# A local-attention transformer on one core: token shift of the layer norm moved from TensorE to DMAs, its application from VectorE to ScalarE

## The chip, the cores and the metric

The kernel runs on one of the eight cores of a Trainium2 chip. A core has five engines, each with an instruction queue of its own that it works through in order: TensorE (PE in the profile; its weight loads are listed as PEld), VectorE (DVE), ScalarE (ACT), GpSimd (POOL) and SyncE (SP), which here does nothing but issue DMAs. An engine waits for another on semaphores. The metric is the device time of one execution in microseconds; before the change it is 1879.1, the median of three runs (1877.21 to 1880.45).

## The reference

The input x is 16 sequences of 128 tokens with 128 features. First comes one cross attention with 16 heads of 8 features, gated by a tanh and added to x. Then, on the layer norm of that, six layers of the following, all in float32, whose result is gated and added:

```python
def shift_tokens(t):                      # second half of the features: one token later
    a, s = jnp.split(t, 2, -1)
    s = jnp.pad(s, ((0, 0), (1, 0), (0, 0)))[:, :-1]
    return jnp.concatenate([a, s], -1)

for i in range(DEPTH):                    # DEPTH = 6
    x = attn_layer(shift_tokens(x), Wqkv[i], q_scale[i], k_scale[i], Wo[i]) + x
    x = ffn_layer(shift_tokens(x), ln_g[i], ln_b[i], W1[i], b1[i], W2[i], b2[i]) + x
```

The attention layer projects to q, k, v of 16 heads with 64 features, normalises q and k per head, multiplies by rotary tables, and lets each window of 32 tokens look at itself and the window before it. The feed-forward layer takes the layer norm of the shifted tokens, (x - mean) / sqrt(var + 1e-5) * g + b, a gated GELU of width 341 and a second product. It is this layer norm, of the shifted tokens after attention, that the change moves.

## The kernel before

A sequence is one tile of 128 tokens on the partitions by 128 features. The whole state z (16 sequences) and the normalised state xn stay in on-chip memory. The program has the cross attention first (to about 225 us), then six layers. A layer is 16 **slots**, one per sequence, and a **tail** that runs the feed-forward on four groups of four sequences, with the first sequence of the next layer woven in.

A slot T works on three sequences at once, each at another point: of sequence T+1 the six projections of 512 columns (two for q, two for k, two for v: each is three matmuls, high and low parts), their squares (ScalarE, `square_chunk`), the rotary products with cosine and sine (VectorE, `times_cos`, `times_sin`), the norms (ScalarE, `norms`), sum and scaling (GpSimd, `add_rotated`, `scale_rotated`) and the transposes of the four q and k chunks (`qk_transpose`, copied out by `qk_out`); of T the scores, in two halves of eight heads (`scores`, `mask`, `row_maxima`, `center`, `exps`), and the first half of the values; of T-1 the second half of the values, the transposes of the attention output (`att_transpose`, `att_out`) and the output projection (`out_project`). The four chunks and two halves are numbered from 0.

The layer norm of a sequence is done in the second slot after its own. VectorE adds the output projection to z (`add_out`). TensorE shifts the second half of the features by a matmul with a shift matrix (`shift_state`) into the bank `y_ps`. VectorE copies that out into `xs`, takes statistics of both halves and their mean and variance (`ln_stats`, `ln_variance`). ScalarE makes the reciprocal root as exp(-0.5 ln(var + eps)) (`ln_std`). VectorE normalises both halves into xn (`ln_apply`). For the last two sequences this happens in the tail.

Nothing schedules the work: each engine's queue is written out by hand, in functions called `slot`, one per engine. `layer_slots` calls them: the first two and the last two slots of a layer are written out, the twelve between run as a hardware loop over pairs, so that each buffer's number (parity) is fixed in the code. Each semaphore counts the sequences (or chunks, or halves) done, and a wait names the count that it needs. SyncE's queue holds, per slot, four DMAs that lay the values out for the window products (`move_v`, after the second `v_out`), and in the tail the reloads of the weights. The bank `tr_ps` is shared by the transposes of q and k and by the transpose of the next sequence's tokens (`x_transpose`, made of the copy `z_stage` that VectorE's `stage` writes, and copied out by ScalarE's four copies in `x_out`).

## Time and profile before

| | |
|---|---|
| median of 3 runs | 1879.1 us (1877.21 to 1880.45) |
| the profiled execution's own time | 1882.15 us |
| its span, first to last instruction | 1880.4 us |
| mean granted clock of TensorE | 0.988 of full speed |
| TensorE busy | 1735.8 us, 92% |
| VectorE busy | 1622.8 us, 86% |
| ScalarE busy | 1379.9 us, 73% |
| GpSimd busy | 1329.8 us, 71% |

The profile lists every instruction with start, duration, source line and the tiles that it writes and reads (written `out<-in`). Idle time of an engine before an instruction stands in brackets with what ended it. Busy times are averages over stages with different limits, so the rows further down look at single stages: the slots, at 14.3 us each, and the tail of a layer. An engine in the rows is named by its short name, and L1343 is line 1343 of the kernel before.

### The profile page before, as it was taken

The numbers are of one execution on the slowest core, as the hardware profiler recorded it, in microseconds if no ns is written. First come the engines' busy times: TensorE is split into PE (matmuls) and PEld (weight loads), VectorE is DVE, ScalarE is ACT, GpSimd is POOL, SyncE is SP. The second block draws the span as 40 slices with busy tenths as digits, with TensorE's granted clock in tenths as the row PEclk, the third lists the DMA queues.
The fourth block names the chain that finished last, engine by engine and source line by source line (L and its number), as shares of the span: only waits on it lengthen the run. The fifth ranks groups of instructions, "written<-read, shape, count | busy, mean of one in ns | idle before, by whom it ended". The sixth has DMA issues, their size and how long they took to land.

```text
span 1880.4 us, 85094 instructions
## 1 busy us (share of the span) xinstructions
PE 1735.8 (92%) x33584; PEld 1367.0 (73%) x33584; DVE 1622.8 (86%) x3868; ACT 1379.9 (73%) x3701; POOL 1329.8 (71%) x1226
## 2 busy tenths in 40 slices
PE   5999789999999998899998999998899998899997
PEld 3455467777777887787786778787787877777776
DVE  5788789999599998699996799996799995899995
ACT  3788668777677876678786677776677776677775
POOL 3555578788388887588885678884788883788882
PEclk9899899999999999999999999999999999999999
DMA  5000011111121111211111211110211110211111
GB/s 132 6 6 4 19 60 36 45 34 36 33 72 35 34 45 25 68 49 34 34 37 33 69 36 43 37 35 24 80 37 34 39 42 24 70 40 40 34 36 49
DMA packets 59088, 77.47 MB, mean 41 GB/s; under 512 B 16608, under 2 KB 31674, under 8 KB 57914
## 3 DMA queue, kind: packets, MB, share of 16 engines
q1 hardware_dynamic: 58938, 75.36, 15.2%
q8 instruction: 108, 1.77, 0.4%
q14 instruction: 42, 0.34, 0.1%
HBM read 22.63 MB, written 1.05 MB: 13 GB/s over the span
## 4 chain that ended last, share of the span: by engine, by line
PE 46%; DVE 28%; issue 13%; ACT 7%; POOL 5%; DVEq 1%; SPq 1%; DMA 0%; ACTq 0%; POOLq 0%
DVE by_sin L1088 8%; PE y_ps L524 8%; DVE by_cos L1088 7%; PE tr_ps L465 5%; PE proj_ps L455 5%; DVE sumsq L1100 5%; PE s_ps L476 5%; PE pv_ps L506 4%; PE s_ps L698 3%; ACT square L817 3%; PE proj_ps L457 3%; PE proj_ps L456 3%; POOL p_sb L1534 2%; PE proj_ps L684 2%; DVE z_stage L1294 1%
## 5 line engine op out<-in xcount | busy, mean ns | idle before, releaser
L1510 POOL TENSOR_TENSOR qk<-by_cos,by_sin 128x512 f32<-128x512 f32 x388 | 497.3, 1282 | 196.5 <-DVE by_sin L1088 196.4
L1517 POOL TENSOR_TENSOR qk<-qk,inv_norm 128x512 f32<-128x512 f32 x388 | 404.7, 1044 | 72.8 <-ACT inv_norm L823 59.6
L1088 DVE TENSOR_TENSOR by_cos<-proj_ps,tab 128x512 f32<-128x512 f32 x364 | 246.4, 677 | 43.2 <-ACT square L817 41.9
L455 PE MATMUL proj_ps<-w_hi,x_hi 128*128 128x512 f32 x546 | 261.0, 478 | 20.7 <-DVE by_sin L1088 18.3
L817 ACT ACTIVATE square<-proj_ps 128x512 f32<-128x512 f32 x364 | 216.8, 596 | 65.3 <-PE proj_ps L457 56.3
L1100 DVE TENSOR_REDUCE sumsq<-square 128x8 f32<-128x512 f32 x388 | 257.9, 665 | 0.0
L465 PE MATMUL tr_ps<-ident,qk 128*128 128x128 f32 x1544 | 239.8, 278 | 18.3 <-ACT x_hi L811 10.5
L1088 DVE TENSOR_TENSOR by_sin<-proj_ps,tab 128x512 f32<-128x512 f32 x364 | 247.0, 679 | 0.0
L1523 POOL TENSOR_TENSOR s_sb<-s_sb,row_max 128x512 f32<-128x512 f32 x192 | 207.2, 1079 | 42.5 <-DVE row_max L1119 41.0
L829 ACT ACTIVATE k_T<-tr_ps 128x512 f32<-128x512 f32 x193 | 115.4, 598 | 157.0 <-PE tr_ps L465 157.0
L465 PEld LDWEIGHTS tr_ps<-ident,qk 128*128 128x128 f32 x1544 | 177.5, 145 | 63.8 <-POOL qk L1517 46.6
L456 PE MATMUL proj_ps<-w_lo,x_hi 128*128 128x512 f32 x546 | 217.9, 399 | 1.0 <-issue 1.0
L457 PE MATMUL proj_ps<-w_hi,x_lo 128*128 128x512 f32 x546 | 218.2, 400 | 0.0
L476 PE MATMUL s_ps<-k_T,q_T 64*32 64x64 f32 x12288 | 165.9, 224 | 29.6 <-issue 10.5
L524 PE MATMUL y_ps<-wo,att_T 128*128 128x128 f32 x1536 | 188.9, 276 | 0.0
L476 PEld LDWEIGHTS s_ps<-k_T,q_T 64*32 64x32 f32 x12288 | 137.1, 105 | 61.9 <-issue 60.4
L524 PEld LDWEIGHTS y_ps<-wo,att_T 128*128 128x128 f32 x1536 | 179.7, 192 | 1.9
L455 PEld LDWEIGHTS proj_ps<-w_hi,x_hi 128*128 128x128 f32 x546 | 103.8, 190 | 83.3 <-DVE by_sin L1088 61.7
L506 PE MATMUL pv_ps<-arena,p_T 64*32 64x65 f32 x7680 | 163.2, 225 | 0.0
L506 PE MATMUL pv_ps<-v,p_T 64*32 64x65 f32 x4608 | 153.1, 224 | 0.2 <-issue 0.2
L851 ACT ACTIVATE att_T<-y_ps 128x512 f32<-128x512 f32 x192 | 114.9, 598 | 51.9 <-PE y_ps L516 51.9
L506 PEld LDWEIGHTS pv_ps<-v,p_T 64*32 64x32 f32 x4608 | 121.4, 105 | 31.5 <-issue 31.0
(173 smaller groups left out, 4167.6 us busy)
## 6 DMA issues: line engine op xcount, KB each, us to landing
arena<-v SPq DMA_DIRECT2D x388, 130.0 KB
w_raw<-in_L_ffn_Wqkv SPq DMA_DIRECT2D x7, 1536.0 KB, 6.6
wo<-in_L_ffn_Wo SPq DMA_DIRECT2D x7, 512.0 KB, 4.0
w_raw<-in_L_ffn_W SPq DMA_DIRECT2D x7, 341.0 KB, 6.0
c_in<-in_ctx SPq DMA_DIRECT2D x16, 64.0 KB, 1.8
xn<-in_fside_BxS SPq DMA_DIRECT2D x1, 1024.0 KB, 6.7
out<-z SPq DMA_DIRECT2D x4, 256.0 KB, 3.1
w<-in_L_ffn_W SPq DMA_DIRECT2D x12, 64.0 KB
```

What stands on the lines that cost most here:

```text
L455: pe.matmul(ps[:], x_hi[:], w_hi[:, col], start=True, stop=False)
L456: pe.matmul(ps[:], x_hi[:], w_lo[:, col], start=False, stop=False)
L457: pe.matmul(ps[:], x_lo[:], w_hi[:, col], start=False, stop=True).then_inc(proj_full, 1)
L465: mm = pe.transpose(tr_ps[:, 128 * j:128 * j + 128], qk[:, c, 128 * j:128 * j + 128], ident[:])
L476: mm = pe.matmul(s_ps[toks, slot_of(r, w), 64 * a:64 * a + 64], q_T[par][feat, PAIRS * h + a, toks], k_T[par][feat, PAIRS * h + a, keys_of ...
L506: mm = pe.matmul(pv2_ps[toks, r, (DH + 1) * a:(DH + 1) * (a + 1)], p_T[keys, h, a, toks], src[keys, PAIRS * h + a, :], start=True, stop=True)
L524: mm = pe.matmul(y_ps[:, 0:D], att_T[:, c, :], wo[:, c, :], start=(c == 0), stop=(c == 7))
L817: act.activation(square[:, c % 2, :], ps[QK_AT[c] % 2][:], ACT.Square).then_inc(squared, 1)
L1088: return dve.tensor_tensor(dst[:, c % 2, :].rearrange("p (h d) -> p h d", d=DH), ps, tb, ALU.mult)
L1100: dve.tensor_reduce(sumsq[:, c, :, 0], square[:, c % 2, :].rearrange("p (h d) -> p h d", d=DH), AX, ALU.add).then_inc(summed, 1)
L1510: pool.tensor_tensor(heads(qk[:, c, :]), heads(by_cos[:, c % 2, :]), heads(by_sin[:, c % 2, :])[:, :, ::-1, :], ALU.add).then_inc(qk_added, 1)
L1517: pool.tensor_tensor(ap, ap, inv_norm[:, c, :].unsqueeze(2).to_broadcast([128, 8, DH]), ALU.mult).then_inc(qk_ready, 1)
```

## The change

The shift is made by two DMAs that write a shifted copy of a sequence, `zs`: the first half of the features as they are, the second half one partition further (row 0 stays zero). One statistic of 128 columns is taken of the copy. The mean is subtracted and the scaling applied by ScalarE, in two steps (`ln_center` gives mean - x, so that the gain g changes its sign once at the start). All of this runs in the third slot after the sequence's own, one later than the residual addition. The third and fourth slots of a layer are now written out too (`layer_slots`), since a sequence three slots back exists only from the fourth slot on. SyncE's queue gets the shift between the moves of v and is written out for a layer. The orders of all four computing engines change. The core of the diff:

```diff
@@ layer_slots
             slot(T0, 0, 0, first=True, behind=0)
             slot(T0 + 1, 1, 1, behind=1)
-            with eng_fori(0, (NB - 4) // 2) as pair:
-                n = pair * 2 + 2
+            slot(T0 + 2, 2, 0, behind=2)
+            slot(T0 + 3, 3, 1)
+            with eng_fori(0, (NB - 6) // 2) as pair:
+                n = pair * 2 + 4
@@ SyncE
+            def shift_z(T, n, par):
+                sp.wait_ge(z_attn, T + 1)
+                sp.wait_ge(xn_ready, T - 1)
+                sp.dma_start(zs[1:128, par:par + 1, D // 2:D], z[0:127, n:n + 1, D // 2:D]).then_inc(z_shifted[par], 16)
+                sp.dma_start(zs[:, par:par + 1, 0:D // 2], z[:, n:n + 1, 0:D // 2]).then_inc(z_shifted[par], 16)
...
-                with sp.Fori(1, NB // 2) as pair:
-                    move_v(L * NB + pair * 2, 0)
-                    move_v(L * NB + pair * 2 + 1, 1)
+                move_v(L * NB + 2, 0)
+                for n in range(NB - 2):
+                    shift_z(L * NB + n, n, n % 2)
+                    if n < NB - 3:
+                        move_v(L * NB + n + 3, (n + 1) % 2)
+                shift_z(L * NB + NB - 2, NB - 2, 0)
                 sp.wait_ge(y_full, L * NB + NB)
...
+                shift_z(L * NB + NB - 1, NB - 1, 1)
@@ TensorE
-            def shift_state(T, src):
-                pe.wait_ge(z_attn, T + 1)
-                pe.matmul(y_ps[:, 0:D // 2], shift[:], src, start=True, stop=True).then_inc(sh_full, 1)
@@ ScalarE
+            def ln_center(T, par):
+                act.wait_ge(xn_ready, T - 1)
+                act.activation(zc[:, par], zs[:, par], ACT.Identity, scale=-1.0, bias=mean_var[:, par, 0:1]).then_inc(zc_ready, 1)
+
+            def ln_apply(T, n, par):
+                act.wait_ge(rstd_ready, T + 1)
+                act.wait_ge(zc_ready, T - NB + 1)
+                act.activation(tile_of(xn, n), zc[:, par], ACT.Copy, scale=rstd[:, par:par + 1]).then_inc(xn_ready, 1)
...
                 act.preload_act_table_set("natural_log_exp_and_others")
                 ln_std(T - 2, 0)
                 ln_std(T - 1, 1)
+                ln_center(T - 2, 0)
+                ln_center(T - 1, 1)
+                ln_apply(T - 2, n - 2, 0)
+                ln_apply(T - 1, n - 1, 1)
                 act.preload_act_table_set("gelu_and_others")
@@ VectorE
-                def ln_stats(T, n, par):
-                    dve.wait_ge(sh_full, T + 1)
-                    dve.tensor_copy(xs[:, par], y_ps[:, 0:D // 2]).then_inc(xs_ready, 1)
-                    dve.bn_stats(stats[:, par, 0], tile_of(z, n, 0, D // 2))
-                    dve.wait_ge(xs_ready, T + 1)
-                    dve.bn_stats(stats[:, par, 1], xs[:, par]).then_inc(stat_done, 1)
+                def ln_stats(T, par):
+                    dve.wait_ge(z_shifted[par], (T - par) * 16 + (32 - 16 * NB))
+                    dve.bn_stats(stats[:, par], zs[:, par]).then_inc(stat_done, 1)
...
-                def ln_apply(T, n, par):
-                    dve.wait_ge(rstd_ready, T + 1)
-                    for lo, src in ((0, tile_of(z, n, 0, D // 2)), (D // 2, xs[:, par])):
-                        last = dve.scalar_tensor_tensor(tile_of(xn, n, lo, lo + D // 2), src, mean_var[:, par, 0:1],
-                                                        rstd[:, par:par + 1].to_broadcast([128, D // 2]), ALU.subtract, ALU.mult)
-                    last.then_inc(xn_ready, 1)
@@ GpSimd, last slot of a layer
                     center(T, 0)
                     w_rest(0, L * 3 + 1)
-                    w_rest(1, L * 3 + 2)
                     center(T, 1)
+                    w_rest(1, L * 3 + 2)
```

The first place where the order counts is TensorE's queue in the middle of a looped slot: the fifth and sixth projections (the rows `proj_ps`, three matmuls each) and the transposition of chunk 1 (`tr_ps<-ident,qk`). Before:

```order
L450 REGISTER_ALU
L455 MATMUL proj_ps<-w_hi,x_hi 128x512 [waits v_ready]
L456 MATMUL proj_ps<-w_lo,x_hi 128x512
L457 MATMUL proj_ps<-w_hi,x_lo 128x512
L452 REGISTER_ALU
L455 MATMUL proj_ps<-w_hi,x_hi 128x512 [waits rotated]
L456 MATMUL proj_ps<-w_lo,x_hi 128x512
L457 MATMUL proj_ps<-w_hi,x_lo 128x512
L465 MATMUL tr_ps<-ident,qk 128x128 [waits tr_evac,qk_ready]
L465 MATMUL tr_ps<-ident,qk 128x128 x3
```

and now, at the same place:

```order
L463 REGISTER_ALU
L468 MATMUL proj_ps<-w_hi,x_hi 128x512 [waits v_ready]
L469 MATMUL proj_ps<-w_lo,x_hi 128x512
L470 MATMUL proj_ps<-w_hi,x_lo 128x512
L478 MATMUL tr_ps<-ident,qk 128x128 [waits tr_evac,qk_ready]
L478 MATMUL tr_ps<-ident,qk 128x128 x3
L465 REGISTER_ALU
L468 MATMUL proj_ps<-w_hi,x_hi 128x512 [waits rotated]
L469 MATMUL proj_ps<-w_lo,x_hi 128x512
L470 MATMUL proj_ps<-w_hi,x_lo 128x512
```

The transposition has moved ahead of the sixth projection; each still waits for its own operand (`rotated` is the sine product, `qk_ready` the scaled chunk).

The second place is VectorE's queue between the second row maxima (`row_max`) and the last rotation of a looped slot. Before:

```order
L1119 TENSOR_REDUCE row_max<-s_sb 128x8 [waits masked]
L1105 TENSOR_REDUCE sumsq_min<-sumsq 128x8 [waits summed]
L1358 REGISTER_ALU [waits rstd_ready]
L1358 SCALAR_TENSOR_TENSOR xn<-z,mean_var,rstd 128x64
L1358 ISA
L1358 SCALAR_TENSOR_TENSOR xn<-xs,mean_var,rstd 128x64
L1127 RECIPROCAL inv_sum<-pv_ps 128x8 [waits pv_full]
L1091 REGISTER_ALU
L1088 TENSOR_TENSOR by_cos<-proj_ps,tab 128x512 [waits qk_added,squared]
```

and now:

```order
L1146 TENSOR_REDUCE row_max<-s_sb 128x8 [waits masked]
L1320 REGISTER_ALU [waits z_ready]
L1321 ISA [waits zt_full]
L1321 TENSOR_SCALAR z_stage<-z 128x128
L1132 TENSOR_REDUCE sumsq_min<-sumsq 128x8 [waits summed]
L1118 REGISTER_ALU
L1115 TENSOR_TENSOR by_cos<-proj_ps,tab 128x512 [waits qk_added,squared]
L1154 RECIPROCAL inv_sum<-pv_ps 128x8 [waits pv_full]
L1115 TENSOR_TENSOR by_sin<-proj_ps,tab 128x512
```

The two normalisations (`xn`) are gone, the staging copy of the next sequence (`z_stage`) has come down to this place from before the third rotation, ahead of the clamp (`sumsq_min`), and the reciprocal of the sums now stands between the last rotation's two products.

The third place is ScalarE's queue from the key copy (`k_T`) of a looped slot on. Before:

```order
L829 ACTIVATE k_T<-tr_ps 128x512 [waits tr_full]
L820 REGISTER_ALU
L821 ACTIVATE log_sq<-sumsq_min 128x8 [waits norm_ready]
L823 ACTIVATE inv_norm<-log_sq 128x8 [waits inv_log]
L815 REGISTER_ALU
L817 ACTIVATE square<-proj_ps 128x512 [waits summed,proj_full]
L806 REGISTER_ALU
L810 ACTIVATE x_all<-tr_ps 64x128 [waits zt_full]
L811 ACTIVATE x_all<-tr_ps 64x127
L810 ACTIVATE x_hi<-tr_ps 64x128
L811 ACTIVATE x_hi<-tr_ps 64x127
L837 REGISTER_ALU
```

and now, from the key copy again:

```order
L836 ACTIVATE k_T<-tr_ps 128x512 [waits tr_full]
L822 REGISTER_ALU
L824 ACTIVATE square<-proj_ps 128x512 [waits summed,proj_full]
L827 REGISTER_ALU
L828 ACTIVATE log_sq<-sumsq_min 128x8 [waits norm_ready]
L830 ACTIVATE inv_norm<-log_sq 128x8 [waits inv_log]
L867 REGISTER_ALU
L868 ACTIVATE zc<-zs,mean_var 128x128 [waits xn_ready]
L813 REGISTER_ALU
L817 ACTIVATE x_all<-tr_ps 64x128 [waits zt_full]
L818 ACTIVATE x_all<-tr_ps 64x127
L817 ACTIVATE x_hi<-tr_ps 64x128
```

The fourth square, before behind the third norm (`log_sq`, `inv_norm`), is now ahead of it, and the centring (`zc`) stands ahead of the copies of the token transpose. Behind those follow now the copy of v and the scaling (`xn`), and then the exponentials, which before came right behind the copies.

## Rows read from the trace of the kernel before

**Rows 1.** The page's chain that ended last: share of the span by engine.

```profile
PE 46%; DVE 28%; issue 13%; ACT 7%; POOL 5%; DVEq 1%; SPq 1%; DMA 0%; ACTq 0%; POOLq 0%
```

**Rows 2.** Window sums, five stretches of layer 3: busy us per engine, then means.

```profile
sum 71.50, PE 69.90 PEld 57.09 DVE 70.43 ACT 56.79 POOL 58.77; mean PE 13.98 PEld 11.42 DVE 14.09 ACT 11.36 POOL 11.75
```

**Rows 3.** Instructions of one line, 813-985.5 us: ns min/median/max, first and last start us.

```profile
L1343 DVE TENSOR_TENSOR z<-z,y_ps x13: 270/273/289, 813.5 to 985.1; 128x128 f32 x12, 128x128 f32<-128x128 f32 x1
```

**Rows 4.** Timeline, TensorE, one slot: start us, duration us, line, operation, tiles, [idle].

```profile
887.00 0.33 PE L529 MATMUL y_ps<-z,shift 128*128 x2
887.16 0.39 PE L465 MATMUL tr_ps<-ident,qk 128*128 128x128 f32 x2
...
887.70 0.25 PE L506 MATMUL pv_ps<-v,p_T 64*32 64x65 f32 x2
...
888.65 0.85 PE L476 MATMUL s_ps<-k_T,q_T 64*32 64x64 f32 x64
...
889.84 0.48 PE L455 MATMUL proj_ps<-w_hi,x_hi 128*128 128x512 f32 x1
...
890.63 0.39 PE L455 MATMUL proj_ps<-w_hi,x_hi 128*128 128x512 f32 x1
...
892.74 0.48 PE L455 MATMUL proj_ps<-w_hi,x_hi 128*128 128x512 f32 x1
...
893.87 0.50 PE L455 MATMUL proj_ps<-w_hi,x_hi 128*128 128x512 f32 x1 [0.18 <-DVE by_sin L1088]
...
895.20 0.25 PE L506 MATMUL pv_ps<-v,p_T 64*32 64x65 f32 x2
...
895.99 0.33 PE L439 MATMUL tr_ps<-ident,z_stage 128*128 128x128 f32 x1
```

**Rows 5.** Groups by line, VectorE, 870-941.5 us: count, busy us, mean ns, idle.

```profile
L1358 DVE SCALAR_TENSOR_TENSOR xn<-xs,mean_var,rstd 128x64 f32 x5 | 5.3, 1061 | 0.0
L1294 DVE TENSOR_SCALAR z_stage<-z 128x128 f32 x5 | 4.3, 861 | 0.0
L1343 DVE TENSOR_TENSOR z<-z,y_ps 128x128 f32 x5 | 1.4, 281 | 0.0
L1358 DVE SCALAR_TENSOR_TENSOR xn<-z,mean_var,rstd 128x64 f32 x5 | 1.3, 270 | 0.0
L1348 DVE BATCH_NORM_STATS2 stats<-z 128x6 f32 x5 | 1.1, 218 | 0.0
L1347 DVE COPY xs<-y_ps 128x64 f32<-128x64 f32 x5 | 1.1, 215 | 0.0
```

**Rows 6.** Timeline of ScalarE in the second half of one slot.

```profile
895.31 0.60 ACT L829 ACTIVATE k_T<-tr_ps 128x512 f32<-128x512 f32 x1 [0.97 <-PE tr_ps L465]
...
897.50 0.27 ACT L811 ACTIVATE x_hi<-tr_ps 64x127 fp32r<-64x127 f32 x1
897.80 0.63 ACT L839 ACTIVATE p_sb<-s_sb 128x512 f32<-128x512 f32 x1
```

**Rows 7.** Waits of the whole span: us in total, times, longest us.

```profile
PE s_ps L476 <- issue: 10.5, 11, 2.0
```

**Rows 8.** Timeline of the end of layer 2, four engines.

```profile
738.99 1.28 POOL L1626 TENSOR_TENSOR f_lo<-f_all,f_hi 128x512 fp32r<-128x512 f32 x1
740.11 0.41 PE L492 MATMUL pv_ps<-ident,p_sb 128*128 128x128 f32 x2 [1.11 <-DVE att L1131]
...
753.46 0.39 SPq L395 DMA_DIRECT2D wo<-in_L_ffn_Wo  x1
...
756.87 0.23 DVE L1294 TENSOR_SCALAR z_stage<-z 128x128 f32<-128x128 f32 x1
...
765.19 0.69 DVE L1088 TENSOR_TENSOR by_cos<-pv_ps,tab 128x512 f32<-128x512 f32 x1 [1.43 <-ACT square L817]
765.79 0.68 DVE L1088 TENSOR_TENSOR by_sin<-pv_ps,tab 128x512 f32<-128x512 f32 x1
```

**Rows 9.** DMA issues: KB each, median us from issue to landing.

```profile
wo<-in_L_ffn_Wo SPq DMA_DIRECT2D x7, 512.0 KB, 4.0
```

More of the change, by code:

```diff
@@ L72, in build @@
         ident = sb("ident", [128, 128])
-        shift = sb("shift", [128, 128])
         band = sb("band", [128, 2 * WINDOW])
@@ L1593, in _, with slot @@
             for L in range(1, LAYERS + 1):
-                def slot(T, n, par, first=False, behind=2, front_on=True, last_front=False):
+                def slot(T, n, par, first=False, behind=3, front_on=True, last_front=False):
                     if first:
```

157 lines of the change are left out of this document (82 added, 75 removed).

## The prediction

> **What bounds the kernel now.** I read the chain first [rows 1]: it runs 46% on TensorE and 28% on VectorE, so two engines bound the kernel in turns, and busy shares of the span don't say what it is worth to unload one of them. That is read from the stage in which both are full: the slots, 96 of them, 16 in each of six layers. The window sums come next [rows 2]: in five stretches of 14.3 us in layer 3 VectorE is busy 14.09 us each, TensorE 13.98, ScalarE 11.36, GpSimd 11.75. The length of a slot is the distance between residual additions, one per slot [rows 3]: 13 of them from 813.5 to 985.1 us, (985.1 - 813.5)/12 = 14.30 us.
>
> TensorE's 13.98 is less firm than it looks, because ends of matmuls overlap; the distance from one start to the next tells more. The timeline of one slot on TensorE [rows 4] shows three places that the change touches. The fifth projection starts at 892.74 and the sixth at 893.87, 1.13 us later, where the third and fourth stand 0.79 apart (889.84, 890.63): 0.34 us are lost waiting for VectorE's product with the sine. The first values (887.70 to 888.65) take 0.95 where the second (895.20 to 895.99) take 0.79: 0.16 us of waiting. And the shift matmul takes 0.16 (887.00 to 887.16). Without the three, TensorE's slot is 14.30 - 0.66 = 13.64 us. That is the new floor: unloading VectorE brings no more than this until TensorE's own work shrinks.
>
> **VectorE, per slot.** Removed are two normalisations (1.061 + 0.270), the copy of the shifted half (0.215) and two statistics of 64 columns (0.218 each): 1.98 us [rows 5]. Added is one statistic of 128 columns. No row shows that form; it lies between one of 64 (0.22) and two (0.44), and I take 0.28, as the 128-wide addition takes 0.281. That is 1.70 of busy time; but an instruction starts some 0.09 us before the former ends (765.19 + 0.69 against 765.79 [rows 8]), and with four instructions fewer about 0.3 of it is such overlap. So VectorE falls by 1.4 us, to 12.7. The staging copy, which stays, takes 0.86 in a slot and 0.23 in the tail, where GpSimd rests [rows 5, 8]; where it now stands, behind the second row maximum, it may cost either.
>
> **ScalarE, per slot.** It gains a centring and a scaling of 128x128. Bounds: 0.27 for a copy of 64x127, 0.63 for the exponential of 128x512 [rows 6]. I take 0.30 each, near the small copy, whose width is the same: 11.36 + 0.60 = 11.96 us, inside 13.64. Both stand in the second half of the slot, where ScalarE had no idle time behind the key copy of 895.31. What makes room is the 0.97 us that it waits just ahead of that copy [rows 6]: the transposition of the second chunk now comes before the sixth projection, some 0.8 us earlier, so that this wait should shrink by about what the two instructions cost.
>
> **Walking the new slot**, from TensorE's start, with the distances above and the order of the change: the scores end at 0.86, the first projection at 1.75, its square at 2.5, and from 2.6 VectorE runs rotation after rotation with one wait of about 0.25 for the third square. The sine product of chunk 2 is ready at 9.3, and the sixth projection, now behind a transposition, wants it at 9.5: the 0.34 us go. The first values find their operand copied, since ScalarE's copy now waits for nothing between. Two new waits show: the staged copy is ready at 10.8 to 11.3 and its transposition due at 11.05 (0 to 0.3 us); and the last transposition waits until ScalarE has taken the token transpose out of the bank, four copies of 0.27 behind the third norm and the centring (0 to 0.4). The walk gives 13.6 to 14.0, and I take 13.7. VectorE's round, 12.7 and some 0.7 of waits, is then 13.4: nearly as long, so there is little in reserve.
>
> **The sum**, against the profiled execution's own 1882.15 us (span 1880.4, and 1.75 around it); the median of the three runs shown is 1879.1, 3.05 less.
> - 72 full slots (the third to the fourteenth of each layer): 72 x (14.30 - 13.70) = 43 us.
> - The first, second and fifteenth slots of each layer lack parts of this work, but have waits of the same kind; 18 at half the gain, 0.3: 5 us.
> - Code: two slots more are written out per layer (the third and fourth; the loop over pairs runs 5 times instead of 6). At the scores TensorE waited 10.5 us for nothing that the profile shows, 11 times and up to 2.0 us [rows 7]. Laid on the 36 slots that run for the first time (four written out and one pair of the loop in each of six layers), that is 0.29 each; 12 more cost 3.5 us. The bounds are nought, if those waits have another cause, and 12 x 2.0 = 24.
> - The tail of a layer: 0 (bounds 1.5 us either way, 9 in all), below.
> 43 + 5 - 3.5 = 44.5 us: 1837.6 for the profiled execution, 1834.6 on the median; I say 1834.
>
> By the Trainium skill (Runtime: NRT & Kernel Launch, Instruction fetch mechanics) code streams in blocks whose boundaries are mostly hidden, and a taken branch is what stalls. By that rule the charge for code would be nought, and the sum 1831; the row names no cause, and no run here shows it yet.
>
> **The tail.** At 740.11 TensorE waits 1.11 us for VectorE, which has two normalisations to do before; they go. Little is won by it, since the first matmul of the feed-forward wants the remainder that GpSimd makes from 738.99 to 740.27, and the new order leaves the same GpSimd work ahead of it [rows 8]. Later ScalarE must do two centrings and two scalings between two table loads: 4 x 0.3 = 1.2 us later for the square that VectorE waits for already (1.43 us before 765.19) [rows 8]. Against this stand the shift matmuls that are gone and some 0.7 us by which VectorE's first gate comes earlier. For the last sequence the shift is issued on SyncE behind the reload of the output weights, which is issued at 753.46 and takes 4.0 us to land [rows 8, 9]: its statistics can start at 757.5 or later, where the stage before them is done at 757.1. In the slots the same DMAs have a whole slot to land, and every move of v on SyncE stays in its place ahead of the values that ask for it.
>
> By the Trainium skill (DMA: Bandwidth & Descriptors, Specifications) pieces under 512 B don't reach line rate, and these are 256 B a row. By that rule the shift may land late in the tail: if it took as long again as the 512 KB, 4.0 us, six tails would cost 24 us and the sum be 1858; no row shows such a transfer's landing.
>
> **Rivals.**
> - No wait is left (0.17): 13.64 us in full slots, 0.6 in the 18 others, 1 us a layer in the tail: 48 + 11 + 6 - 3.5 = 61 us, 1818.
> - The chain only moves (0.18): the last transposition waits for ScalarE's copies, or VectorE for squares, and slots settle at 14.05: 72 x 0.25 - 3.5 = 14.5 us, 1865. For it: the clamp of chunk 2 now stands behind the staged copy, and norms, centring and copies queue behind that clamp. A shift that lands late in the tail would come out about here too.
> - No change (0.04): slots stay within 0.05 us, since TensorE alone bounds them; against it stands TensorE's named wait for VectorE.
> - Slower (0.09): ScalarE becomes the bound. Its idle time, 14.30 - 11.36 = 2.94 us a slot, is spread over waits for results of the same slot. If these stay and 0.60 comes on top, a slot takes 14.9; at half, 14.6, which is 72 x 0.3 + 3.5 = 25 us: 1904. It decides from the point where less than 0.6 of the 2.94 is used up; the exponentials and the query copy behind the scaling are then late. Against it: the 0.97 wait moves.
> My forecast has 0.52.
>
> **How the numbers follow.** The forecast's own range, with slots of 13.6 to 13.9, is 1820 to 1850. The range for 8 in 10 takes in most of the first two rivals: 1808 to 1867. About 0.2%, 3.8 us, is what a measurement here tells from no change. Faster: 0.52 + 0.17 + 0.18 = 0.87; same 0.04; slower 0.09.
>
> **What would show it.** Right: residual additions 13.6 to 13.9 us apart; no normalisation on VectorE, and its busy time near 12.7 a slot; the sixth projection right behind the second chunk's transposition, with no wait for the sine product; ScalarE near 12.0 a slot; tails as long as before. Wrong: a wait of more than 0.4 us before the last transposition for ScalarE's copy of x; the shifted rows landing later than the statistics ask; idle time of VectorE that grows by what was taken off it; new TensorE waits without a named cause.

## The result, and the profile after

The changed kernel takes 1831.5 us (median of four runs, 1826.2 to 1835.0) against 1879.8 for the kernel before: a ratio of 0.975, 95% interval 0.9721 to 0.978. The prediction said 1834. The profiled execution took 1835.0 us (span 1833.3) against 1882.2 (span 1880.4), so 47.1 us of span are to be placed. That the total was met does not mean that its terms were: the slots gave back 12 us more than forecast, the ends of the layers took 11 us that the forecast had at nought, and the reason given for the slots turned out to be a part of the reason only.

The chain that ended last, as the page of the changed kernel has it, answers to [rows 1]:

```profile
PE 74%; issue 8%; POOL 6%; DVE 5%; ACT 4%; DMA 2%; SPq 1%; POOLq 0%; DVEq 0%; ACTq 0%
```

VectorE's share fell from 28% to 5%; TensorE now has three quarters of the chain. The window sums of five slots of the third layer, 864.7 to 933.0 us, answer to [rows 2]:

```profile
sum 68.30, PE 67.61 PEld 56.67 DVE 63.32 ACT 58.93 POOL 58.31; mean PE 13.52 PEld 11.33 DVE 12.66 ACT 11.79 POOL 11.66
```

VectorE is at 12.66 us a slot where 12.7 was forecast, ScalarE at 11.79 for 11.96. VectorE's idle time in a slot grew from 14.30 - 14.09 = 0.21 to 13.66 - 12.66 = 1.00 us, so that more than half of the 1.43 us taken off it came back as waiting, and idle time that grows by what was taken off is one of the prediction's signs of being wrong. The residual additions of the third layer, as in [rows 3], in the view of one line's instructions (count, ns min/median/max, first and last start):

```profile
L1372 DVE TENSOR_TENSOR z<-z,y_ps x13: 273/276/280, 809.1 to 974.6; 128x128 f32 x10, 128x128 f32<-128x128 f32 x3
```

(974.6 - 809.1)/12 is 13.79 us, with one slot of 14.8 among them. Taken from one slot's first score matmul to the next one's, the other slots of the loop are 13.65 to 13.70, and the two full slots that are written out ahead of it 13.40 and 13.42 (13.41 where nothing disturbs them).

The timeline of TensorE in one slot of the loop, as in [rows 4]:

```profile
868.41 0.25 PE L519 MATMUL pv_ps<-v,p_T 64*32 64x65 f32 x2
...
869.40 0.85 PE L489 MATMUL s_ps<-k_T,q_T 64*32 64x64 f32 x64
...
873.08 0.48 PE L468 MATMUL proj_ps<-w_hi,x_hi 128*128 128x512 f32 x1
...
873.86 0.60 PE L478 MATMUL tr_ps<-ident,qk 128*128 128x128 f32 x4
874.21 0.48 PE L468 MATMUL proj_ps<-w_hi,x_hi 128*128 128x512 f32 x1
...
875.09 0.25 PE L519 MATMUL pv_ps<-v,p_T 64*32 64x65 f32 x2
...
875.88 0.33 PE L452 MATMUL tr_ps<-ident,z_stage 128*128 128x128 f32 x1
```

From the fifth projection to the second values it is now 875.09 - 873.08 = 2.01 us, where [rows 4] have 895.20 - 892.74 = 2.46; the wait for the sine product is gone. The shift matmul, which stood elsewhere in the slot, is gone too. The first values still take 869.40 - 868.41 = 0.99 us to the scores: their 0.95 was not a wait that the change could remove.

VectorE's two changed groups in the same five slots (count, busy us, mean ns, idle), for [rows 5]:

```profile
L1321 DVE TENSOR_SCALAR z_stage<-z 128x128 f32 x5 | 2.1, 429 | 0.0
L1376 DVE BATCH_NORM_STATS2 stats<-zs 128x6 f32<-128x128 f32 x5 | 1.4, 285 | 0.0
```

The wide statistic takes 0.285 us (0.28 assumed), and the staging copy 0.43, just between its 0.86 and 0.23. ScalarE in the second half of the slot, for [rows 6]:

```profile
874.49 0.60 ACT L836 ACTIVATE k_T<-tr_ps 128x512 f32<-128x512 f32 x1
875.20 0.60 ACT L824 ACTIVATE square<-proj_ps 128x512 f32<-128x512 f32 x1
...
876.04 0.39 ACT L868 ACTIVATE zc<-zs,mean_var 128x128 f32<-128x128 f32 x1
876.33 0.25 ACT L817 ACTIVATE x_all<-tr_ps 64x128 f32<-64x128 f32 x1
...
877.95 0.39 ACT L873 ACTIVATE xn<-zc,rstd 128x128 f32 x1
878.24 0.62 ACT L846 ACTIVATE p_sb<-s_sb 128x512 f32<-128x512 f32 x1
```

The key copy waits for nothing, where it waited 0.97 us. The centring and the scaling are busy 0.39 us each, but the next instruction starts 0.29 us behind each (876.33, 878.24): the 0.30 of the forecast. For [rows 7], the waits of the whole span:

```profile
PE s_ps L489 <- issue: 11.9, 13, 1.7
PE tr_ps L681 <- issue: 1.5, 1, 1.5
```

Where the 47.1 us are, by the first score matmul of each slot in both traces: the 72 full slots went from 1035.9 to 989.9 us (-46.0), the first, second and fifteenth slots from 258.4 to 247.9 (-10.5), all ahead of the slots -1.6, and the last slots with the ends of the layers, to the next layer's first score, from 346.8 to 358.0 (+11.1, before rounding).

### The profile page after: what moved, and what is told of

Read it like the earlier page. It is cut to its first block, busy times and chain, and to the rows that moved or that the text cites. A ratio compares the mean times of both kernels' runs of the same rounds, so it can differ in the third digit from the quotient of the medians.

```text
span 1833.3 us, 84182 instructions
## 1 busy us (share of the span) xinstructions
PE 1696.9 (93%) x33392; PEld 1360.7 (74%) x33392; DVE 1486.4 (81%) x3486; ACT 1424.8 (78%) x3893; POOL 1325.0 (72%) x1226
## 3 DMA queue, kind: packets, MB, share of 16 engines
HBM read 22.56 MB, written 1.05 MB: 13 GB/s over the span
## 4 chain that ended last, share of the span: by engine, by line
PE 74%; issue 8%; POOL 6%; DVE 5%; ACT 4%; DMA 2%; SPq 1%; POOLq 0%; DVEq 0%; ACTq 0%
PE tr_ps L478 9%; PE y_ps L537 9%; PE proj_ps L468 9%; PE s_ps L489 8%; PE pv_ps L519 8%; PE proj_ps L470 7%; PE proj_ps L469 7%; PE pv_ps L505 4%; PE y_ps L529 4%; PE s_ps L707 3%; POOL p_sb L1552 2%; DMA zs<-z 2%; PE proj_ps L693 1%; PE tr_ps L452 1%; PE proj_ps L694 1%
## 5 line engine op out<-in xcount | busy, mean ns | idle before, releaser
L1115 DVE TENSOR_TENSOR by_cos<-proj_ps,tab 128x512 f32<-128x512 f32 x364 | 251.5, 691 | 61.3 <-ACT square L824 56.3
L1127 DVE TENSOR_REDUCE sumsq<-square 128x8 f32<-128x512 f32 x388 | 262.1, 675 | 0.0
L478 PE MATMUL tr_ps<-ident,qk 128*128 128x128 f32 x1544 | 235.0, 275 | 14.2 <-POOL qk L1535 12.2
L478 PEld LDWEIGHTS tr_ps<-ident,qk 128*128 128x128 f32 x1544 | 189.5, 142 | 60.3 <-POOL qk L1535 19.1
L1541 POOL TENSOR_TENSOR s_sb<-s_sb,row_max 128x512 f32<-128x512 f32 x192 | 203.3, 1059 | 11.7 <-DVE row_max L1146 11.0
L489 PE MATMUL s_ps<-k_T,q_T 64*32 64x64 f32 x12288 | 167.6, 224 | 31.0 <-issue 11.9
L840 ACT ACTIVATE v<-proj_ps 128x512 f32<-128x512 f32 x182 | 108.9, 598 | 84.8 <-PE proj_ps L470 82.7
L1139 DVE TENSOR_TENSOR s_sb<-s_ps,band 128x512 f32<-128x512 f32 x192 | 131.8, 686 | 50.1 <-PE s_ps L489 44.1
L1146 DVE TENSOR_REDUCE row_max<-s_sb 128x8 f32<-128x512 f32 x192 | 130.8, 681 | 3.5
```

Source lines behind the costliest of these rows:

```text
L478: mm = pe.transpose(tr_ps[:, 128 * j:128 * j + 128], qk[:, c, 128 * j:128 * j + 128], ident[:])
L489: mm = pe.matmul(s_ps[toks, slot_of(r, w), 64 * a:64 * a + 64], q_T[par][feat, PAIRS * h + a, toks], k_T[par][feat, PAIRS * h + a, keys_of ...
L1115: return dve.tensor_tensor(dst[:, c % 2, :].rearrange("p (h d) -> p h d", d=DH), ps, tb, ALU.mult)
L1127: dve.tensor_reduce(sumsq[:, c, :, 0], square[:, c % 2, :].rearrange("p (h d) -> p h d", d=DH), AX, ALU.add).then_inc(summed, 1)
```

## The experiments

All ratios are to the kernel before, run on the same chip; the changed kernel's own is 0.975 (0.9721 to 0.978). For full slots the table gives the start of the first and last of seven residual additions in the loop of the third layer, and a sixth of their distance.

| kernel | ratio, 95% interval | first, last start (us) | us a slot |
|---|---|---|---|
| before | 1 | 870.7, 956.5 | 14.30 |
| before_unnormed | 0.9992 (0.9974 to 1.0011) | 876.1, 961.9 | 14.30 |
| before_swap | 0.9973 (0.9958 to 0.9988) | 863.7, 948.9 | 14.20 |
| unnormed_swap | 0.9973 (0.9951 to 0.9994) | 868.5, 953.7 | 14.20 |
| third_link | 0.9937 (0.9918 to 0.9957) | 863.3, 948.2 | 14.15 |
| changed | 0.975 (0.9721 to 0.978) | 851.0, 933.1 | 13.68 |
| norms_back | 0.9839 (0.9807 to 0.987) | 856.6, 940.7 | 14.02 |
| ve_two | 0.9967 (0.9953 to 0.998) | 863.4, 948.7 | 14.22 |
| no_swap | 1.005 (1.0028 to 1.0072) | 872.2, 958.0 | 14.30 |
| te_more | 0.9777 (0.974 to 0.9814) | 847.9, 930.7 | 13.80 |
| se_two | 0.9752 (0.9719 to 0.9786) | 852.0, 934.2 | 13.70 |

**One order put back.** On TensorE, in the changed kernel:

```
                         project(T + 1, 4)
-                        qk_transpose(T + 1, 1)
                         project(T + 1, 5)
+                        qk_transpose(T + 1, 1)
```

> The changed kernel with one piece of TensorE's order put back: the sixth projection stands again ahead of the transposition of the second chunk. In the changed kernel the sine product that the sixth projection waits for ends about 0.11 us after that place would be reached. Theory (the new place hides the wait for VectorE's sine product): the wait returns at 0.1 to 0.2 us a slot, 84 to 90 slots: +8 to +17 us, about 1843. Rival (VectorE's relief alone brings the product early enough): within 3 us of 1831.

Measured: 1888.7 us, ratio 1.005. Neither expectation: not 12 us but the whole gain goes. In the trace the slots of the loop are back at 14.30 us; all full slots together stay 8.5 us under the kernel before (1027.4 against 1035.9), and the ends of the layers are longer still (361.6 against 346.8). The timeline of ScalarE and VectorE in a slot of that kernel says why:

```profile
896.06 0.20 ACT L864 ACTIVATE rstd<-log_var 128x1 f32<-128x1 f32 x1
897.20 0.60 ACT L836 ACTIVATE k_T<-tr_ps 128x512 f32<-128x512 f32 x1 [0.93 <-PE tr_ps L478]
897.69 0.59 ACT L824 ACTIVATE square<-proj_ps 128x512 f32<-128x512 f32 x1
...
897.15 0.15 DVE L1132 TENSOR_REDUCE sumsq_min<-sumsq 128x8 f32<-128x16 f32 x1
898.31 0.69 DVE L1115 TENSOR_TENSOR by_cos<-proj_ps,tab 128x512 f32<-128x512 f32 x1 [1.01 <-ACT square L824]
```

ScalarE takes its instructions in order: while it waits 0.93 us for the transposition of the second chunk, the square of the fourth chunk stands behind, and VectorE, relieved as it is, waits 1.01 us for that square. With the transposition ahead of the sixth projection the same key copy starts without a wait. The 0.97 us of [rows 6], which the prediction took as room for ScalarE's two new instructions, is part of what sets the slot.

**VectorE's load alone, in the kernel before.**

```
-                        ln_apply(T - 2, n - 2, par)
+                        dve.wait_ge(rstd_ready, T - 1)
+                        dve.sem_inc(xn_ready, 1)
```

> The kernel before with the two normalisations of VectorE in the slots left out (the normalised rows of all but two sequences of a layer are not written); its order, the shift by a matmul and all else stay. Theory (VectorE's load is what made the slots 14.30 us; the matmul and the order are worth some 0.3 us a slot on their own): full slots fall to about 13.95, 84 slots by 0.35: -29 us, about 1850. Rival (the new order carries the gain, and VectorE's idle time only grows): slots stay within 0.1 us of 14.30, 1872 to 1879.

Measured: 1881.1 us, ratio 0.9992, no change. The theory falls. VectorE's busy time falls from 14.09 to 13.14 us a slot, the slot stays at 14.30, and the timeline has the difference back as waiting, 0.42 and 0.50 us:

```profile
887.25 0.21 DVE L1127 RECIPROCAL inv_sum<-pv_ps 128x8 f32<-128x8 f32 x1 [0.42 <-PE pv_ps L506]
887.96 0.69 DVE L1088 TENSOR_TENSOR by_cos<-proj_ps,tab 128x512 f32<-128x512 f32 x1 [0.50 <-ACT square L817]
...
886.46 0.60 ACT L829 ACTIVATE k_T<-tr_ps 128x512 f32<-128x512 f32 x1 [0.97 <-PE tr_ps L465]
```

**The swap alone, and the swap with the load gone, in the kernel before.** The first is the opposite of the diff above (transposition ahead of the sixth projection), the second adds it to the diff just shown.

> The kernel before with one piece of TensorE's order changed: the transposition of the second chunk stands ahead of the sixth projection, as in the changed kernel. All else, VectorE's normalisations too, stays. Theory (two limits lie close together: ScalarE's wait for that transposition, and VectorE, whose instructions of a slot start 14.0 to 14.1 us apart in all when it never waits): slots fall from 14.30 only to 14.0 to 14.15, 84 slots: -12 to -25 us, about 1862. Rival (the swap alone carries the gain): slots at 13.8 or less, 1838 or less. Second rival (VectorE alone sets the slot): within 5 us of 1880.

> The kernel before with both the two normalisations of VectorE in the slots left out (the normalised rows of all but two sequences of a layer are not written) and the transposition of the second chunk ahead of the sixth projection. Theory (neither limit alone sets the slot, so that both must go): slots fall to 13.8, the new TensorE floor of 13.65 and the shift matmul's 0.16: 84 slots by 0.5, -42 us, about 1838. Rival (the rest of the new order is needed too): over 1860.

Measured: 1871.2 and 1871.6 us, 0.9973 both. The first lies short even of the theory's lower end: by the ratio it gains 5 us, which is the edge of the second rival's case (VectorE alone sets the slot). That reading doesn't hold with the load gone as well: the second run is its own rival's case, and even both together are worth 5 us. In the second the key copy waits no more, but ScalarE and VectorE wait further on:

```profile
877.92 0.60 ACT L829 ACTIVATE k_T<-tr_ps 128x512 f32<-128x512 f32 x1
879.22 0.21 ACT L821 ACTIVATE log_sq<-sumsq_min 128x8 f32<-128x8 f32 x1 [0.70 <-DVE sumsq_min L1105]
879.61 0.60 ACT L817 ACTIVATE square<-proj_ps 128x512 f32<-128x512 f32 x1
...
880.24 0.69 DVE L1088 TENSOR_TENSOR by_cos<-proj_ps,tab 128x512 f32<-128x512 f32 x1 [0.61 <-ACT square L817]
```

The square has now the third chunk's norms ahead of it, which wait for VectorE. The changed kernel has these two the other way round.

**That order too, from both sides.** On ScalarE, added to the kernel just shown (third_link), and put back in the changed kernel (norms_back, the opposite diff):

```
-                        norms(T + 1, 2)
                         square_chunk(T + 1, 3)
+                        norms(T + 1, 2)
```

> The kernel before with three things changed: the two normalisations of VectorE in the slots left out (the normalised rows of all but two sequences of a layer are not written), the transposition of the second chunk ahead of the sixth projection on TensorE, and on ScalarE the square of the fourth chunk ahead of the logarithm and exponential for the third chunk's norms, as in the changed kernel. The run with the first two alone still waits, 0.70 us on ScalarE for the third chunk's clamped sums and behind that 0.61 us on VectorE for the fourth square. Theory (a ring through ScalarE's order paces the slot, and this is its last link): slots fall from 14.2 to 13.8 to 13.9, the floor of 13.65 with the shift matmul: 1872 - 84 x 0.3 to 0.4, about 1843. Rival (there is a further link, in VectorE's or GpSimd's order): 1862 or more.

> The changed kernel with one piece of ScalarE's order put back: the logarithm and exponential of the third chunk's norms stand again ahead of the square of the fourth chunk. There the clamped sums are ready at 875.57 us of the profiled execution, the square starts at 875.20. Theory (ScalarE's order is one of the links): the square comes 0.85 us later, VectorE's fourth rotation waits 1.0 us more, of which the wait of 0.5 ahead of the first mask takes up half: slots of 13.65 grow by 0.4 to 0.6, 84 slots: +34 to +50 us, about 1872. Rival (VectorE, with its load gone, takes it up): within 5 us of 1831.

Measured: 1865.3 and 1848.0 us, 0.9937 and 0.9839. In the changed kernel this order is worth some 17 us, 14.02 - 13.68 = 0.34 a slot: a link, but a smaller one than expected. VectorE's wait for the fourth square grows from 0.24 to 1.05 us, and a part of it is taken up further on (the wait ahead of the first mask falls from 0.53 to 0.23, and one of 0.21 behind it goes). In the kernel before, three links are still not enough; the rival stands. What is late next there can be read on TensorE and GpSimd:

```profile
871.66 0.48 PE L455 MATMUL proj_ps<-w_hi,x_hi 128*128 128x512 f32 x1
...
872.63 0.44 PE L465 MATMUL tr_ps<-ident,qk 128*128 128x128 f32 x2
...
871.53 1.05 POOL L1518 TENSOR_TENSOR qk<-qk,inv_norm 128x512 f32<-128x512 f32 x1
```

The fifth projection and the transposition are 0.97 us apart where they are 0.78 apart in the changed kernel: the transposition starts when GpSimd has scaled that key (871.53 + 1.05 = 872.58). That is 0.19 of the 0.47 us between 14.15 and 13.68; the shift matmul is another 0.16 (887.00 to 887.16 [rows 4]); the rest was not taken apart.

**The load back on VectorE, in the changed kernel.**

```
+                    if behind >= 3 and front_on:
+                        for h in range(2):
+                            dve.scalar_tensor_tensor(spare[:, h, 0:D // 2], x_res[:, h, 0:D // 2], x_mv[:, 0, 0:1],
+                                x_rstd[:, 0:1].to_broadcast([128, D // 2]), ALU.subtract, ALU.mult)
                     sums_inverse(T, 0)
```

> The changed kernel with two more instructions on VectorE in each slot from the fourth to the fifteenth of a layer: the normalisation of 128x64 as the kernel before had it, twice, into a spare tile that nobody reads, ahead of the second reciprocal. Theory (with the new order VectorE would still set the slot if it had its old load): 1.2 to 1.3 us more, of which the 0.5 us wait ahead of the first mask hides a part: slots of 13.65 grow to 14.1 or more, 72 slots by 0.4 to 0.7, +29 to +50 us, 1860 to 1881. Rival (the order carries the gain, VectorE's load does not matter): within 5 us of 1831.

Measured: 1870.5 us, ratio 0.9967, 14.22 us a slot: the theory's figures. So VectorE's relief is needed as well, once the order lets it count. The four runs from before and the three from the changed kernel agree in this: no part gives more than 12 us alone or in the combinations tried, and the lack of one takes some 17 us (norms), 40 (load) or all (swap). In the kernel before a round of waits through TensorE, ScalarE, VectorE and GpSimd sets the slot: where a run shortened it in one place, its rows show the wait at the next.

**Is TensorE now the bound?** One more matmul in each of 90 slots, and two more copies on ScalarE:

```
+                if m == 2 and banks is proj_ps and (not isinstance(T, int) or T > NB):
+                    pe.matmul(ps[:], x_hi[:], w_hi[:, col], start=True, stop=True)
```

```
                         ln_apply(T - 3, n - 3, 1 - par)
+                        act.activation(spare[:, 0], x_res[:, 0], ACT.Copy)
+                        act.activation(spare[:, 1], x_res[:, 1], ACT.Copy)
                     exps(T, 1)
```

> The changed kernel with one more matmul of 128x512 on TensorE ahead of the third projection of each sequence that a slot prepares (its result is overwritten by the projection). Three such matmuls start 0.80 us apart in all, so it is worth 0.26 to 0.27 us; 90 slots. Theory (TensorE alone sets the new slot, without a gap): +23 to +24 us, about 1855, and slots of 13.92. Rival (other engines leave TensorE gaps that take it up): +12 or less.

> The changed kernel with two more instructions on ScalarE in each slot from the fourth of a layer on: copies of 128x128 into a spare tile that nobody reads, ahead of the second exponential; they double what the change brought to ScalarE, 0.29 us each from start to start. Theory (ScalarE has room: 1.67 us a slot in which it waits): slots stay within 0.05 of 13.65, 0 to +5 us. Rival (ScalarE is the next bound, since its order lets nothing overtake): the full 0.58 us in 72 slots or more, +40 us, about 1873.

Measured: 1835.5 us (0.9777) and 1831.4 us (0.9752). ScalarE has room: its 0.58 us cost nothing, and the rival "slower" of the prediction is far off. The matmul costs less than the theory: 4 us, and its interval (0.974 to 0.9814) overlaps the changed kernel's, so the slots say more than the time. A written-out slot goes from 13.41 to 13.65, 0.24 of the 0.26 that the matmul is worth, but a slot of the loop only from 13.68 to 13.80. TensorE sets the written-out slots nearly alone; in the loop it has about 0.12 us of gaps that a matmul can fill. One of these can be seen: the scores behind the first values start 0.99 us after them in the loop (868.41, 869.40) and 0.90 in a written-out slot (1062.99, 1063.89).

**No loop at all.**

```
-            with eng_fori(0, (NB - 6) // 2) as pair:
-                n = pair * 2 + 4
-                slot(T0 + n, n, 0)
-                slot(T0 + n + 1, n + 1, 1)
+            for n in range(4, NB - 2):
+                slot(T0 + n, n, n % 2)
```

> The changed kernel with all sixteen slots of a layer written out, no loop over pairs. In the profile of the changed kernel a looped slot takes 13.65 us and a written-out one 13.41; TensorE's stalls with no named cause come to 13.2 us over 36 slots that run for the first time, 0.37 each. Theory (each slot that runs for the first time pays about 0.37 for its code): 60 looped slots gain 0.24 each, 14.4 us, 48 more first runs cost 17.8: +3, about 1834, and the unnamed stalls of TensorE rise to about 30 us. Rival (the stalls belong to taken branches and the loop's ends, and straight code is fetched ahead): the stalls fall under 10 us and the time to about 1815.

Measured: 1843.3 us, ratio 0.9798 (0.9766 to 0.983): slower than the loop by some 9 us in the ratios, with intervals that just overlap, where the theory said 3. Undisturbed slots are indeed 13.41 us, but the waits without a cause grew from the 11.9 us shown above to

```profile
PE s_ps L487 <- issue: 25.5, 18, 2.0
```

and the 72 full slots came to 998.6 us, 33 above 72 x 13.41: 0.46 us each on average, more than the 0.24 that a slot of the loop costs. Not all of this is the waits: in four of these slots, of 16.6 to 17.0 us, TensorE's granted clock also fell behind such a wait (a mean of 0.90 from 612.8 to 629.9 us, which is 1.7 us). And the full slots are 8.7 us of the 10.8 that the span is longer; the ends of the layers, where the clock fell in five of six, are another 6.1 (364.1 us), and the rest of the program is shorter. That the waits are for code is argued, not shown, but they go with it: the packets of the instruction queue rise from 138 to 262. The expectation counts 36 first runs for the changed kernel, which has 48 (six slots and one pair of the loop in each of six layers): by that count it is 13.2/48 = 0.28 each, and the theory's sum 14.4 - 13.2 = 1.2 us faster, not 3 slower.

By the Trainium skill (Runtime: NRT & Kernel Launch, Instruction fetch mechanics) block boundaries in straight code are mostly hidden, a taken branch out of the code fetched ahead stalls, and full unrolling is preferred where possible. Here the straight program has the more stalls, 18 for 13 at the scores, and is the slower one.

**The ends of the layers.** First the reload of the output weights behind the last shift:

```
+                shift_z(L * NB + NB - 1, NB - 1, 1)
                 sp.wait_ge(y_full, L * NB + NB)
...
-                shift_z(L * NB + NB - 1, NB - 1, 1)
```

> The changed kernel with one thing moved: on SyncE the reload of the output weights is issued behind the last sequence's shift instead of ahead of it. Theory (the shift of the last sequence lands late because its two transfers are issued behind the 512 KB reload): VectorE's 2.33 us wait for the shifted rows at the end of a layer shrinks to under 0.5, the second gate of the second group and with it TensorE's feed-forward come some 1.7 us earlier, six times: -10 us, about 1821. Rival (the shift is late by its own 256-byte pieces, or the tails are longer because of ScalarE's four norm operations): the wait stays near 2 us, or goes without the tails getting shorter, and the time stays at 1831 within 3.

In the changed kernel the timeline at the end of the third layer is, for SyncE's issues, VectorE and TensorE:

```profile
998.39 0.40 SPq L407 DMA_DIRECT2D wo<-in_L_ffn_Wo  x1
998.89 0.64 SPq L388 DMA_DIRECT2D zs<-z  x1
999.57 2.30 SPq L389 DMA_DIRECT2D zs<-z  x1
...
1004.36 0.29 DVE L1376 BATCH_NORM_STATS2 stats<-zs 128x6 f32<-128x128 f32 x1 [2.33 <-DMA zs<-z]
...
1005.50 0.46 PE L693 MATMUL proj_ps<-f_hi,w_hi 128*85 128x512 f32 x1 [1.81 <-DVE h_T L1451]
```

and with the reload behind it:

```profile
994.41 0.87 SPq L389 DMA_DIRECT2D zs<-z  x1
995.32 0.60 SPq L408 DMA_DIRECT2D wo<-in_L_ffn_Wo  x1
...
997.66 0.29 DVE L1376 BATCH_NORM_STATS2 stats<-zs 128x6 f32<-128x128 f32 x1 [0.59 <-DMA zs<-z]
...
1001.62 0.50 PE L693 MATMUL proj_ps<-f_hi,w_hi 128*128 128x512 f32 x1 [1.14 <-POOL f_lo L1643]
```

The cause of the late shift is right: the issue falls from 2.30 to 0.87 us and the wait from 2.33 to 0.59. The 10 us do not follow: measured 1827.5 us, ratio 0.9714 (0.9687 to 0.9741), which overlaps the changed kernel's, and in the fourth layer the stretch from the last slot's first score to the next layer's takes 57.2 us in both. TensorE's wait for VectorE's gate is gone at this place, and instead of it the next feed-forward matmul waits 1.14 us for GpSimd's remainder; over the whole span the waits for the gate fall from 24.9 to 17.0 us, and those for the remainder rise from 10.8 to 17.2. From issue to use the second transfer takes 997.66 - 994.41 = 3.25 us by itself and 4.79 behind the reload, but it is not what bounds the layer's end. By the Trainium skill (DMA: Bandwidth & Descriptors, Specifications) pieces under 512 B don't reach line rate, but by its section Why small descriptors are slow (HBM only) transfers from SBUF to SBUF, as these are, don't suffer that penalty. So the prediction's 24 us for the shift had no ground in that rule; how much of the 3.25 us goes by the size of the pieces no run here shows.

What else is longer is seen in the windows of these stretches (length, busy us and instructions by engine, then TensorE's granted clock, DMA share, GB/s). Before, fourth and fifth layer:

```profile
1271.30:1327.80 56.50, 49.38 (x603) 40.37 (x602) 34.60 (x73) 34.83 (x67) 26.79 (x21) 1.00 0.12 30
1545.20:1601.70 56.50, 49.65 (x603) 40.51 (x602) 33.86 (x73) 34.83 (x67) 26.81 (x21) 1.00 0.12 30
```

The changed kernel, the same two layers, and below them four stretches of 3 us out of the second:

```profile
1237.90:1295.10 57.20, 48.63 (x597) 39.77 (x597) 30.06 (x62) 37.41 (x77) 26.50 (x21) 1.00 0.13 33
1500.80:1562.10 61.30, 51.71 (x598) 42.29 (x597) 29.94 (x62) 37.57 (x77) 26.56 (x21) 0.94 0.12 30
...
1515.80:1518.80 3.00, 1.44 (x40) 0.87 (x34) 1.92 (x5) 0.69 (x1) 0.25 (x1) 0.99 0.01 2
1518.80:1521.80 3.00, 3.00 (x12) 2.61 (x13) 0.75 (x1) 0.60 (x1) 0.00 (x0) 0.50 0.00 0
1533.80:1536.80 3.00, 0.95 (x3) 0.63 (x3) 1.13 (x3) 2.98 (x4) 1.65 (x2) 0.83 0.01 1
1536.80:1539.80 3.00, 3.00 (x10) 2.39 (x9) 0.75 (x1) 2.91 (x10) 0.00 (x0) 0.60 0.03 8
```

So two things are added. An undisturbed end takes 57.2 instead of 56.5 us. And twice in the fifth layer TensorE's granted clock falls to its lower level (0.50, 1.2 GHz), each time just behind a wait for VectorE's gate, of 1.56 us before 1518.67 and of 2.22 us before 1535.85: in the first of the four stretches it was busy 1.44 of 3 us, and the third, with 0.95, already holds the first microsecond of the second fall. It then does half the work for about 3 us, which twice over is most of the 4.1 us between 57.2 and 61.3. Of the six layers' ends the clock fell in three in the changed kernel (means of 0.97, 0.94 and 0.92 in the third, fifth and sixth layer); in the kernel before the first five are all at 1.00 (0.96 in the last), and in the four kernels made from it too. The ends are not the only place: in the kernel before it fell in one slot each of the fourth, fifth and sixth layer.

TensorE's waits for VectorE over the whole span, for the gate (`h_T`) and for the attention output (`att`), show what changed at the ends. They are in us in total, times and longest. Before:

```profile
PE pv_ps L492 <- DVE att L1131: 7.3, 12, 1.1
PE proj_ps L684 <- DVE h_T L1431: 6.9, 12, 0.8
```

The changed kernel, which has no such wait for `att`:

```profile
PE proj_ps L693 <- DVE h_T L1451: 24.9, 18, 2.3
```

The wait for the attention output went, as the prediction said, but the wait for the gate grew by more: 14.2 us became 24.9. The second experiment goes against both, with the reload behind the shift as well. In this order the diff has ScalarE at the end of a layer, VectorE's instruction that takes the place (once for each of the two last sequences), VectorE's first gate, and GpSimd:

```
                 ln_std(T - 1, 1)
-                ln_center(T - 2, 0)
-                ln_center(T - 1, 1)
-                ln_apply(T - 2, n - 2, 0)
-                ln_apply(T - 1, n - 1, 1)
+                act.sem_inc(zc_ready, 2)
...
+                    dve.tensor_scalar(tile_of(xn, n), zs[:, par], mean_var[:, par, 0:1], neg_rstd[:, par:par + 1],
+                                      ALU.subtract, ALU.mult).then_inc(xn_ready, 1)
...
+                f_gate(0, 0)
                 sums_inverse(T - 1, 1)
...
                 f_rest(0)
+                w_rest(1, L * 3 + 2)
                 w_rest(2, L * 3 + 3)
```

> The changed kernel with four edits at the end of a layer: the reload of the output weights behind the last shift; the normalisation of the last two sequences on VectorE (one instruction of 128x128 each, and one for the sign), not on ScalarE between two table loads; GpSimd's first feed-forward remainder ahead of its second third of the weights' remainder; VectorE's first gate ahead of the values of the last sequence. Theory (the tails are longer because ScalarE's norm operations come late, 0.65 us a layer, and because TensorE's longer waits there are followed by stretches at the lower clock, some 1.5 us each, five in the profiled execution): tails of 56.5 us or less, granted clock of the tails 1.00, 1831 - 11 = 1820 or less. Rival (the lower clock comes whatever the waits are, and the tail is bound elsewhere): tails stay at 57 to 60 us, 1826 to 1831.

Measured: 1814.9 us (median of seven, of which the profiled execution, 1823.8, is the slowest), ratio 0.9669 (0.9646 to 0.9692): better than the theory's figure, and faster than both kernels, since its interval lies below the changed kernel's. The windows of its fourth and fifth layer's ends, and TensorE's waits for VectorE over the whole span:

```profile
1235.50:1290.90 55.40, 48.40 (x597) 39.60 (x596) 31.85 (x66) 36.31 (x73) 25.96 (x21) 1.00 0.13 33
1497.80:1556.20 58.40, 50.92 (x598) 41.86 (x596) 31.56 (x66) 36.22 (x73) 26.15 (x21) 0.94 0.13 32
...
PE pv_ps L683 <- DVE att L1157: 5.4, 4, 1.6
PE proj_ps L695 <- DVE h_T L1459: 2.4, 6, 0.4
```

Undisturbed ends fell to 55.4 to 55.7 us, below the 56.5 that was hoped for, and the wait for the gate from 24.9 to 2.4. The clock still falls in three of six (0.94 in the second and fifth layer, 0.98 in the last), so that the theory is right on the waits and only in part on the clock. It put the waits down to ScalarE's norm operations, where the rows name VectorE's gate; which of the four edits gave how much was not tried.

## Why the prediction came out right, and where it was wrong

- **The ends of the layers: wrong.** The term was 0 with bounds of 9 us either way; it measured +11.1. The prediction saw the pieces (ScalarE's norm operations 1.2 us later, the shift behind the reload) and set against them that VectorE's first gate comes some 0.7 us earlier. That step failed: TensorE waits longer for VectorE there, 24.9 us for 14.2 in all, and all of it for the gate. The undisturbed end is 0.7 us longer, 4 us in six. The rest is mostly in the fifth and the last layer, where the clock fell (61.3 for 56.5 and 65.7 for 62.9) and which no part of the sum had, and in the second (58.5 for 56.6), which has a wait without a cause of 1.5 us. In the third it fell too (58.0), but there the kernel before had 57.8 with such a wait. The late shift, which the prediction named, is real but hidden by GpSimd's remainder, as reload_behind shows.
- **Full slots: size nearly right (43 forecast, 46.0 measured), reason incomplete.** A slot of the loop is at 13.68, the 13.70 of the walk. But "unloading VectorE" was taken as what makes the gain, with the new orders as help. The runs show that neither is enough and both are needed: the load gone alone gives nothing and the swap alone 5 us, while the load put back loses 40 us and the swap put back all. The prediction had read the right row for it, the 0.97 us on ScalarE, and used it only as cover for ScalarE's new work.
- **The floor of 13.64: right as a number, wrong as a limit.** It was put together from 0.34 (sine product), 0.16 (values) and 0.16 (shift matmul). Measured are 0.45 at the fifth and sixth projection, nothing at the values, and the shift matmul's 0.16. And TensorE can do 13.41 where no loop runs; in the loop it still took up half of one more matmul (te_more).
- **First, second, fifteenth slots: too small.** 5 us forecast, 10.5 measured, 0.58 a slot: they take 12.95, 13.4 and 13.36 us undisturbed, and gained nearly as much as full slots (0.64).
- **Code: not shown.** The charge was 3.5 us. The unnamed waits at the scores rose from 10.5 to 11.9, and one of 1.5 at the feed-forward's transposition is new: 2.9 us. But over all traces these waits at the scores are 10.3 to 11.9 us in the five kernels with four slots written out and 7.4 to 13.5 in the eight with six, so that twelve more first runs don't stand out; only with all written out (25.5) do they. With the slots the forecast is 43 + 5 - 3.5 = 44.5 against 56.5 measured, which holds those waits already.
- **Durations.** Statistic 0.285 for 0.28, norm operations 0.29 apart for 0.30, VectorE 12.66 for 12.7, ScalarE 11.79 for 11.96, none of the two new waits (0 to 0.3 behind the staged copy, 0 to 0.4 before the last transposition): right, and the ScalarE that had room is confirmed by se_two.
- **The total** is right by luck in part: 12 us more from the slots and 11 us less from the ends cancel, with 1.6 us from the part ahead of the slots.

Open are: which links beyond those tried and GpSimd's scaling hold the kernel before at 14.15 us in third_link, where the new places of the staging copy and of the reciprocal, and the shift by DMAs in itself, were not tried alone; what in a slot of the loop takes 0.24 us more than in a written-out one; and why the clock falls in some ends of layers and not in others with much the same waits.

## What to carry to other kernels

When a chain runs through two engines in turns and taking load off one gives nothing, look at the engine between them, which takes its queue in order: a single instruction waiting there (0.97 us for a transposition) holds back everything queued behind it, and it is the order on the third engine that decides whether the saved load counts. Try a change's parts from both sides, one part added to the old kernel and one part taken from the new, since here the first showed almost nothing and the second nearly everything. At seams between stages, count also what a longer wait of TensorE may do to its clock, and don't let two small plusses and minuses stand for nought.

## What the runs showed of the hardware

- The same slot takes 13.41 us written out and 13.65 to 13.70 in a loop body, each time it runs. The loop is still the better choice here: with all slots written out a full slot is 0.46 us above 13.41 on average (no_loop), falls of the clock included.
- TensorE's granted clock fell to 0.50 for some 3 us behind waits of 1.56 and 2.22 us at the end of one layer, which took 61.3 us where the same end at full clock takes 57.2. Of the first five ends of a layer none had such a fall in the five traces with the order of before, and two or three did in each of the eight traces of the changed kernel and those made from it with its loop.
- An SBUF-to-SBUF transfer of 128 rows of 256 B takes 0.5 to 1.0 us to issue on SyncE (90 of 96 in the changed kernel), and 2.2 to 2.7 us as the second one behind a load of 512 KB (the other six); with the load behind it, 0.5 to 0.9 at the same place (reload_behind).
- The same copy of 128x128 on VectorE took 0.86 us at its place before and 0.43 at the new one.
